# A gated convolution with a routed expert layer on one core: DVE's order at the end of the gate stage, the place of the raw output weights, and the entry into the first expert

## The chip, the cores and the metric

The kernel runs on one core of a Trainium2 chip. The metric is the device time of one execution in microseconds (us). TensorE is called PE, VectorE DVE, ScalarE ACT, GpSimd POOL, and SyncE SP; SP only issues transfers (DMAs).

## The reference

The input x holds 8 batches of 512 tokens with 256 features. Two layers follow each other, each with a normalised input and a normalised output that is added to its input. The first projects to 512 channels, runs two causal depthwise convolutions of 64 taps, gates each by the sigmoid of the other, and projects back. The second picks, for each batch and each of 16 experts, the 64 tokens with the highest probability, and runs a gated two-layer network on them.

```python
z = jnp.einsum('bth,eh->bet', x, w_in) + b_in[None, :, None]
za, zb = (z[:, :h, :], z[:, h:, :])
ca = _causal_dw_conv(za, w_a, b_a)
cb = _causal_dw_conv(zb, w_b, b_b)
cat = jnp.concatenate([ca * sigmoid(cb), cb * sigmoid(ca)], axis=1)
return jnp.einsum('bet,he->bth', cat, w_out) + b_out[None, None, :]
...
router_logits = jax.nn.silu(hidden_states @ router_w1) @ router_w2
expert_probs = jax.nn.softmax(router_logits.transpose(0, 2, 1), axis=-1)
expert_weights, token_indices = jax.lax.top_k(expert_probs, cap)
expert_inputs = jax.vmap(lambda h, i: h[i])(hidden_states, token_indices)
gate = jax.nn.silu(jnp.einsum('becd,edf->becf', expert_inputs, w1))
value = jnp.einsum('becd,edf->becf', expert_inputs, w2)
expert_out = jnp.einsum('becf,efd->becd', gate * value, w3)
...
x = x + _layernorm(attn(_layernorm(x)))
x = x + _layernorm(ffn(_layernorm(x)))
```

## The kernel before

Every engine runs its own program, written out by hand in the order in which it runs; semaphores are the only links. The stages follow each other on PE: projection of the 8 batches (up to about 63 us), convolution in 16 chunks of 16 channels (64 to 123 us), gate stage in 16 steps of 256 tokens (123 to 219 us), its drain and the choice of tokens (219 to 256 us), 16 experts (256 to 546 us), and the last normalisation. Products that need full precision are made of three: each operand is split into a rounded part and a rest (`hi`, `lo`), and `three` (L610) multiplies hi by hi, hi by lo and lo by hi.

**The output weights.** `x_region` is one buffer of eight tiles of 1024 columns. Batches of x pass through tiles 0 to 3 in turn (`XRING` = 4), so batches 4 to 7 are the last in them. `raw_wout`, the raw output weights, lies in tile 0. SP loads it (L372) once batch 4 has been turned by PE and read by DVE; PE turns it at the end of the projection (`turn_wout`, L659, which raises `wout_T`). The convolution's weights (`hankel`) come in a ring of `HRING` = 4 slots of two tiles each: slot 0 is tiles 4 and 5, slot 1 tiles 6 and 7, slot 2 tiles 0 and 1, slot 3 tiles 2 and 3. For each slot SP clears two corners from a tile of zeros (L383) and loads three pieces (L377). A semaphore for each pair of slots counts the cleared corners, and PE waits for both slots of a pair before it starts the chunk of the first of them. All of SP's issues go through one queue in the order of the program, so whatever SP waits for holds up what is written behind it.

**The drain of the gate stage.** A unit u of 256 tokens goes from engine to engine: `bias_y`, `stats_y`, `stats_done(u, 0)` on DVE; an inverse square root on POOL (L477); `add_residual`, `partial_x1`, `stats_done(u, 1)` on DVE; POOL again; `shift_of_h` on DVE; `norm_h` on ACT; `turn_h` on PE; `keep_hT` on ACT; `route1` on PE (L774); `router_sigmoid` on ACT (L1021); `activate_router` on DVE (L1324); `route2` on PE (L782). `route1(u + 1)` waits for `activate_router(u)`. Beside this DVE searches the highest logits, eight at a time: `search(0, lo, hi)` runs steps of the search over the first half of the tokens (known early), 23 in all, and `search(1, ...)` those over the second half, whose first step waits for `route2` of the last unit. Each step takes one of MAX, MAX_INDEX and MATCH_REPLACE (L1339, L1341, L1344). The order is the list of calls in `drain`. PE runs transposes of an identity matrix in between (`keep_busy`, L730), whose result nobody reads.

**The entry into the first expert.** POOL gathers the tokens of expert 0 with four indirect DMAs of 128 rows (L548), then those of expert 1 with four more. PE turns two gathers at a time (`turn_first(0)`, `turn_first(1)`, L847); ACT rounds each half of 256 token columns (`round_first`, L1083) and DVE takes the rest (`split_first`, L1479). `gate_value(0, 0, ...)` then multiplies gate and value weights of the first two of four blocks of hidden features with all 512 token columns, 24 matmuls in four groups, and `turn_rows(1, 1)` (L856) turns the tokens of expert 1. `gate_mm` and `value_mm` tell ACT and DVE that a group is done.

## Time and profile before

| | us |
|---|---|
| median of 3 runs (lowest, highest) | 592.49 (592.15, 593.11) |
| the profiled execution, its own time | 589.82 |
| its span in the profile | 588.0 |
| PE busy, share of the span | 520.6, 89% |
| DVE busy, share of the span | 365.2, 62% |
| chain that ended last, by engine | PE 67%, issue 12%, DVE 10%, POOL 5%, DMA 3% |

The chain that ended last is followed back from the last instruction, at each step to what released it; "issue" in it is time in which an engine waited for nothing that the profile shows. Idle time of an engine that is not on that chain costs nothing. PEclk is the granted clock of PE as a share of its full speed: 1.00 is 2.4 GHz and 0.50 is 1.2 GHz. Matmuls overlap each other, so that the distance from one start to the next is what one costs in a row of them, and not its own duration. The profiled execution is 2.67 us shorter than the median of the runs.

### The profile page before, as it was taken

To read this page: it belongs to the slowest core of one execution; us is meant where nothing else is said; L and a number is where in the kernel's file an instruction comes from. 1 tells how busy PE (TensorE), PEld (TensorE's weight loads), DVE (VectorE), ACT (ScalarE), POOL (GpSimd) and SP (SyncE) were. 2 spreads that over 40 slices of the span, in tenths; PEclk is the share of its full clock that TensorE was granted. 3 is DMA by queue.
4 is the path that set the end of the run, shared out by engine and by line. 5 is a ranking of instruction groups with operands and counts; after the bars stand their busy time and mean duration, and the time that the engine had idled before them with its cause. 6 is when DMAs were issued, how large, how long until landed. Compare 5 with 4: busy or idle time off the path is not lost.

```text
span 588.0 us, 10712 instructions
## 1 busy us (share of the span) xinstructions
PE 520.6 (89%) x3670; PEld 461.3 (78%) x3670; DVE 365.2 (62%) x825; ACT 295.6 (50%) x504; POOL 256.0 (44%) x239
## 2 busy tenths in 40 slices
PE   7999899999999996769999999999999999999200
PEld 5788899988788874647888989888999888899200
DVE  5987435349899995954854456655455655453394
ACT  3555545444455542524655554655555665544064
POOL 1334000002222221546076666676666676633676
PEclk9999999999999998798999999999999999999755
DMA  9471698523434336116365566765566675413875
GB/s 241 135 166 33 151 254 234 157 73 101 125 116 135 123 117 222 65 46 196 118 157 118 115 163 165 178 161 117 110 164 162 177 169 116 102 23 37 174 246 205
DMA packets 64643, 83.33 MB, mean 142 GB/s; under 512 B 9824, under 2 KB 51680, under 8 KB 63584
## 3 DMA queue, kind: packets, MB, share of 16 engines
q1 hardware_dynamic: 51648, 65.30, 36.7%
q0 software_dynamic: 12288, 16.79, 16.2%
q10 hardware_dynamic: 672, 0.79, 0.5%
q8 instruction: 21, 0.34, 0.2%
q14 instruction: 14, 0.11, 0.1%
HBM read 60.44 MB, written 21.36 MB: 139 GB/s over the span
## 4 chain that ended last, share of the span: by engine, by line
PE 67%; issue 12%; DVE 10%; POOL 5%; DMA 3%; ACT 1%; SPq 1%; POOLq 0%; ACTq 0%; DVEq 0%
PE ps L610 51%; PE ps L720 9%; POOL rstd L477 3%; PE ps L856 2%; DVE bn L1160 1%; PE ps L755 1%; DVE fin_bn L1525 1%; DMA ffn_sum<-yrow,rowT 1%; DMA x_region<-in_L_attn_x 1%; DVE idx L1341 1%; DVE fin_scal L1535 1%; DMA x_region<-zeros 1%; PE ps L620 1%; DVE zw L1339 1%; PE ps L774 1%
## 5 line engine op out<-in xcount | busy, mean ns | idle before, releaser
L1489 DVE TENSOR_TENSOR hid<-ps,silu 128x512 f32<-128x512 f32 x64 | 44.3, 692 | 114.6 <-PE ps L610 101.8
L477 POOL TENSOR_TENSOR rstd<-vare,mhalf 128x2 f32<-128x2 f32 (+1 forms) x40 | 30.4, 760 | 191.8 <-DVE vare L1173 191.8
L610 PE MATMUL ps<-rT_hi,w_hi 128*128 128x512 f32 x256 | 100.7, 394 | 1.4 <-DVE rT_lo L1479 1.4
L610 PE MATMUL ps<-rT_lo,w_hi 128*128 128x512 f32 x256 | 100.3, 392 | 0.0
L610 PE MATMUL ps<-rT_hi,w_lo 128*128 128x512 f32 x256 | 100.1, 391 | 0.0
L556 POOL DMA_INDIRECT ffn_sum<-yrow,sidx x48 | 78.0, 1625 | 46.9 <-ACT yrow L1104 39.5
L610 PE MATMUL ps<-w_hi,hid_hi 128*128 128x256 f32 x256 | 73.6, 287 | 0.0
L610 PE MATMUL ps<-w_lo,hid_hi 128*128 128x256 f32 x256 | 72.4, 283 | 0.0
L610 PE MATMUL ps<-w_hi,hid_lo 128*128 128x256 f32 x256 | 72.4, 283 | 0.0
L1090 ACT ACTIVATE silu<-ps 128x512 f32<-128x512 f32 x64 | 38.3, 599 | 54.4 <-PE ps L610 54.4
L548 POOL DMA_INDIRECT stage<-ffn_tokens,gidx x48 | 53.8, 1120 | 21.1 <-issue 11.0
L755 PE MATMUL ps<-woutT,zw 128*128 128x256 f32 x256 | 60.3, 380 | 1.0 <-DVE zw L1293 1.0
L720 PE MATMUL ps<-zw,x_region 128*64 128x64 f32 x1024 | 57.9, 276 | 1.8 <-DVE zw L1247 1.0
L720 PEld LDWEIGHTS ps<-zw,x_region 128*64 128x64 f32 x1024 | 57.7, 206 | 2.1 <-DVE zw L1247 1.2
L610 PEld LDWEIGHTS ps<-rT_hi,w_hi 128*128 128x128 f32 x256 | 48.5, 189 | 11.5 <-DVE rT_lo L1479 1.8
L610 PEld LDWEIGHTS ps<-rT_hi,w_lo 128*128 128x128 f32 x256 | 48.4, 189 | 10.3
L610 PEld LDWEIGHTS ps<-rT_lo,w_hi 128*128 128x128 f32 x256 | 48.6, 190 | 9.4
L1459 DVE TENSOR_TENSOR w_lo<-stage,w_hi 128x1024 fp32r<-128x1024 f32 x44 | 53.6, 1218 | 0.0
L755 PEld LDWEIGHTS ps<-woutT,zw 128*128 128x128 f32 x256 | 47.2, 190 | 7.2 <-issue 1.4
L610 PEld LDWEIGHTS ps<-w_lo,hid_hi 128*128 128x128 f32 x256 | 49.1, 192 | 0.0
L610 PEld LDWEIGHTS ps<-w_hi,hid_lo 128*128 128x128 f32 x256 | 49.1, 192 | 0.0
L610 PEld LDWEIGHTS ps<-w_hi,hid_hi 128*128 128x128 f32 x256 | 49.1, 192 | 0.0
(160 smaller groups left out, 975.4 us busy)
## 6 DMA issues: line engine op xcount, KB each, us to landing
stage<-in_L_ffn_w SPq DMA_DIRECT2D x48, 512.0 KB, 5.1
x_region<-hankel_rows SPq DMA_DIRECT2D x16, 512.0 KB, 5.1
x_region<-in_L_attn_x SPq DMA_DIRECT2D x8, 512.0 KB, 4.3
x_region<-hankel_rows SPq DMA_DIRECT2D x32, 128.0 KB, 5.6
zw<-in_L_attn_x SPq DMA_DIRECT2D x16, 256.0 KB, 2.6
ffn_sum<-zeros SPq DMA_DIRECT2D x16, 256.0 KB, 2.5
ffn_tokens<-zw SPq DMA_DIRECT2D x16, 256.0 KB, 2.2
stage<-ffn_sum SPq DMA_DIRECT2D x8, 512.0 KB, 5.7
```

The source lines that it names most:

```text
L477: pool.tensor_tensor(rstd[k][s][:, 0:n], vare[k][s][:, 0:n], mhalf[:, 0:n], ALU.pow).then_inc(rstd_done, 1)
L548: pool.indirect_dma_start(out=rows[s][:, k, :], out_offset=None, in_=h_dram, in_offset=bass.IndirectOffsetOnAxis(ap=numbers[:, k:k + 1], a ...
L556: pool.indirect_dma_start(out=acc_dram, out_offset=bass.IndirectOffsetOnAxis(ap=numbers[:, k:k + 1], axis=0), in_=yrow[s][:, k, :], in_off ...
L610: op = pe.matmul(o, a, m, start=n == 0, stop=n == len(todo) - 1)
L620: op = pe.transpose(ps[:, 2 * s + k, i * P:(i + 1) * P], x_in[b % XRING][:, i, k * P:(k + 1) * P], ident[:, :])
L720: op = pe.matmul(ps[a * BLK:(a + 1) * BLK, 2 * s + g, c * W:(c + 1) * W], hankel[s][:, :, a * PAIRS + cc], zw[:, a, 0:W, q * PAIRS + cc], ...
L755: op = pe.matmul(ps[:, 4, i * D:(i + 1) * D], gated[s][:, c, i * P:(i + 1) * P], woutT[:, c, :], start=c == 0, stop=c == CB - 1)
L774: op = pe.matmul(ps[:, 5, 0:STOK], rw1_sb[:, k, :], hT[:, k, :], start=k == 0, stop=k == DB - 1)
L856: op = pe.transpose(ps[:, k, i * P:(i + 1) * P], rows[s][:, i, k * P:(k + 1) * P], ident[:, :])
L1090: act.activation(silu[f % 2][:, :], ps[:, 2 + 2 * (f % 2), :], ACT.Silu).then_inc(silu_ready, 1)
L1459: op = dve.tensor_tensor(lo[s][:, :, :], raw[s], hi[s][:, :, :].bitcast(F32), ALU.subtract)
L1489: dve.tensor_tensor(hid[f % 2][:, :], ps[:, 3 + 2 * (f % 2), :], silu[f % 2][:, :], ALU.mult).then_inc(hid_ready, 1)
```

## The change

Three things are changed.

1. `raw_wout` lies in tile 2 in place of tile 0 (`WOUT_SLOT` = 2). Its load waits for batch 6 to be turned and read, and not for batch 4, and the wait for `wout_T` stands before slot 3 is filled, and no longer before slot 2.
2. The calls in DVE's `drain` stand in another order. No call is added or removed.
3. The first two blocks of the first expert's gate and value products are made with half of the token columns at a time (`first_gate_value`). The first half of the columns is multiplied for block 0 ahead of `turn_first(1)`, and for block 1 behind it. `split_first(0)` raises a semaphore of its own, `first_lo`. `keep_busy(3)` ahead of it becomes `keep_busy(8)`.

```diff
+WOUT_SLOT = 2
...
-    raw_wout = xr_view(0, DB * C2).rearrange("p (k e) -> p k e", e=C2)
+    raw_wout = xr_view(WOUT_SLOT * TILE4, DB * C2).rearrange("p (k e) -> p k e", e=C2)
...
-        sp.wait_ge(xT_ready, XRING + 1)
-        sp.wait_ge(x_bn, XRING + 1)
+        sp.wait_ge(xT_ready, XRING + WOUT_SLOT + 1)
+        sp.wait_ge(x_bn, XRING + WOUT_SLOT + 1)
         sp.dma_start(raw_wout, w_out.rearrange("(k p) e -> p k e", p=P)).then_inc(wout_in, 16)
...
             if q == HRING // 2:
                 sp.wait_ge(xT_ready, B)
                 sp.wait_ge(x_bn, B)
+            if q == HRING - 1:
                 sp.wait_ge(wout_T, 1)
             clear_corners(q)
             load_chunk(q, q)
...
+        def first_gate_value(f, half):
+
+            pe.wait_ge(w12_lo_ready, 1)
+            pe.wait_ge(first_lo if half == 0 else rlo_ready, 1)
+            at = slice(f * P, (f + 1) * P)
+            part = slice(half * T // 2, (half + 1) * T // 2)
+            for n, (hi, lo) in enumerate(((w1_hi[0], w1_lo[0]), (w2_hi[0], w2_lo[0]))):
+                op = three(ps[:, 2 + 2 * f + n, part], [(hi[:, k, at], lo[:, k, at], rT_hi[0][:, k, part], rT_lo[0][:, k, part])
+                                                        for k in range(DB)])
+                if half == 1:
+                    op.then_inc((gate_mm, value_mm)[n], 1)
...
         turn_first(0)
-        keep_busy(3)
+        keep_busy(8)
+        first_gate_value(0, 0)
         turn_first(1)
-        gate_value(0, 0, range(FB // 2))
+        first_gate_value(1, 0)
+        first_gate_value(0, 1)
+        first_gate_value(1, 1)
         turn_rows(1, 1)
         gate_value(0, 0, range(FB // 2, FB))
...
-            activate_router(NS - 4)
-            search(0, 4, 5)
+            search(0, 4, 6)
             add_residual(NS - 2, 0)
             partial_x1(NS - 2, 0)
+            stats_done(NS - 2, 1)
             bias_y(NS - 1, 1)
-            stats_done(NS - 2, 1)
+            shift_of_h(NS - 2, 0)
             stats_y(NS - 1, 1)
-            activate_router(NS - 3)
             stats_done(NS - 1, 0)
-            shift_of_h(NS - 2, 0)
-            search(0, 5, 6)
+            activate_router(NS - 4)
+            search(0, 6, 7)
             add_residual(NS - 1, 1)
             partial_x1(NS - 1, 1)
-            search(0, 6, 7)
             stats_done(NS - 1, 1)
-            activate_router(NS - 2)
+            activate_router(NS - 3)
             search(0, 7, 8)
             shift_of_h(NS - 1, 1)
-            search(0, 8, 18)
+            activate_router(NS - 2)
+            search(0, 8, 17)
             activate_router(NS - 1)
-            search(0, 18, SEARCH)
+            search(0, 17, SEARCH)
...
-            if half == 1:
-                op.then_inc(rlo_ready, 1)
+            op.then_inc(first_lo if half == 0 else rlo_ready, 1)
```

SP's queue at slots 1 to 3 of the convolution's weights before. Rows `x_region<-zeros` are corners, and rows `x_region<-hankel_rows` pieces of a slot.

```order
L383 DMA x_region<-zeros 32x1024 x2
L377 DMA x_region<-hankel_rows 32x1024
L377 DMA x_region<-hankel_rows 64x2048
L377 DMA x_region<-hankel_rows 32x1024
L383 DMA x_region<-zeros 32x1024 [waits wout_T,x_bn,xT_ready]
L383 DMA x_region<-zeros 32x1024
L377 DMA x_region<-hankel_rows 32x1024
L377 DMA x_region<-hankel_rows 64x2048
L377 DMA x_region<-hankel_rows 32x1024
L383 DMA x_region<-zeros 32x1024 x2
L377 DMA x_region<-hankel_rows 32x1024
```

The same place now.

```order
L384 DMA x_region<-zeros 32x1024 x2
L378 DMA x_region<-hankel_rows 32x1024
L378 DMA x_region<-hankel_rows 64x2048
L378 DMA x_region<-hankel_rows 32x1024
L384 DMA x_region<-zeros 32x1024 [waits x_bn,xT_ready]
L384 DMA x_region<-zeros 32x1024
L378 DMA x_region<-hankel_rows 32x1024
L378 DMA x_region<-hankel_rows 64x2048
L378 DMA x_region<-hankel_rows 32x1024
L384 DMA x_region<-zeros 32x1024 [waits wout_T]
L384 DMA x_region<-zeros 32x1024
L378 DMA x_region<-hankel_rows 32x1024
```

The wait for `wout_T` has moved from the corners of slot 2 behind the pieces of slot 2, to the corners of slot 3.

DVE's queue at the start of the drain before, from the statistics of unit 14's output on. The row that waits for `rsig_ready` is `activate_router(12)`, the rows that wait for `y_rstd` begin `add_residual(14)`.

```order
L1173 TENSOR_SCALAR vare00<-mv00 128x2 [waits y_stats]
L1324 TENSOR_TENSOR zw<-ps,zw 128x256 [waits r2_ready,rsig_ready]
L1341 MAX_INDEX idx<-zw 128x8 [waits top_step0]
L1304 SCALAR_TENSOR_TENSOR x_region<-zw,rstd00 128x256 [waits xres_loaded0,y_rstd]
L1304 SCALAR_TENSOR_TENSOR x_region<-zw,rstd00 128x256
L1160 BN_STATS bn601<-x_region 128x6 [waits x1_ready]
L1160 BN_STATS bn601<-x_region 128x6
```

The same place now, and behind it the place to which `activate_router(12)` has gone (the rows between are the rest of unit 14 and the statistics of unit 15).

```order
L1190 TENSOR_SCALAR vare00<-mv00 128x2 [waits y_stats]
L1358 MAX_INDEX idx<-zw 128x8 [waits top_step0]
L1361 MATCH_REPLACE zw<-zw 128x256 [waits top_step0]
L1321 SCALAR_TENSOR_TENSOR x_region<-zw,rstd00 128x256 [waits xres_loaded0,y_rstd]
L1321 SCALAR_TENSOR_TENSOR x_region<-zw,rstd00 128x256
L1177 BN_STATS bn601<-x_region 128x6 [waits x1_ready]
```

```order
L1184 BN_AGGR mv10<-bn610 128x2 [waits y_bn]
L1184 BN_AGGR mv10<-bn610 128x2
L1190 TENSOR_SCALAR vare10<-mv10 128x2 [waits y_stats]
L1341 TENSOR_TENSOR zw<-ps,zw 128x256 [waits r2_ready,rsig_ready]
L1356 MAX zw<-zw 128x8 [waits top_step0]
L1321 SCALAR_TENSOR_TENSOR x_region<-zw,rstd10 128x256 [waits xres_loaded1,y_rstd]
```

`activate_router(12)` stood ahead of `add_residual(14)`, and stands now behind the output statistics of unit 15.

PE's queue at the first expert before: the second gather, the three idle transposes, and the other two gathers stand ahead of the first product.

```order
L847 MATMUL ps<-ident,stage 128x128 [waits first_gathered1]
L847 MATMUL ps<-ident,stage 128x128
L730 MATMUL ps<-ident 128x128 x3
L847 MATMUL ps<-ident,stage 128x128 [waits first_gathered2]
L847 MATMUL ps<-ident,stage 128x128
L847 MATMUL ps<-ident,stage 128x128 [waits first_gathered3]
L847 MATMUL ps<-ident,stage 128x128
L610 MATMUL ps<-rT_hi0,w1_hi0 128x512 [waits w12_lo_ready,rlo_ready]
L610 MATMUL ps<-rT_lo0,w1_hi0 128x512
```

The same place now, and behind the first twelve matmuls of 256 columns the turn of the second half.

```order
L849 MATMUL ps<-ident,stage 128x128 [waits first_gathered1]
L849 MATMUL ps<-ident,stage 128x128
L732 MATMUL ps<-ident 128x128 x8
L612 MATMUL ps<-rT_hi0,w1_hi0 128x256 [waits first_lo,w12_lo_ready]
L612 MATMUL ps<-rT_lo0,w1_hi0 128x256
L612 MATMUL ps<-rT_hi0,w1_lo0 128x256
```

```order
L612 MATMUL ps<-rT_hi0,w2_lo0 128x256
L849 MATMUL ps<-ident,stage 128x128 [waits first_gathered2]
L849 MATMUL ps<-ident,stage 128x128
L849 MATMUL ps<-ident,stage 128x128 [waits first_gathered3]
L849 MATMUL ps<-ident,stage 128x128
L612 MATMUL ps<-rT_hi0,w1_hi0 128x256 [waits first_lo,w12_lo_ready]
```

Twelve matmuls on the first half stand ahead of the last two gathers, and twelve more behind them wait for the first half alone.

## Rows read from the trace of the kernel before

**Rows 1.** Timeline of PE, 60 to 130 us: start us, us, engine, instruction [idle before it, and releaser].
```profile
61.02 0.28 PE L610 MATMUL ps<-win_lo,xT_hi 128*128 128x256 f32 x1
61.14 0.28 PE L610 MATMUL ps<-win_hi,xT_lo 128*128 128x256 f32 x1
...
63.98 7.40 PE L720 MATMUL ps<-zw,x_region 128*64 128x64 f32 x128 [0.97 <-DVE zw L1247]
72.24 50.55 PE L720 MATMUL ps<-zw,x_region 128*64 128x64 f32 x896 [0.86 <-DMA x_region<-zeros]
```

**Rows 2.** Timeline of SP's DMA issues, 20 to 110 us.
```profile
33.56 0.37 SPq L372 DMA_DIRECT2D x_region<-in_L_attn_w_out  x1
...
63.11 1.14 SPq L383 DMA_DIRECT2D x_region<-zeros  x2
```

**Rows 3.** Timeline, PE's turn of the seventh batch of x.
```profile
45.17 1.03 PE L620 MATMUL ps<-ident,x_region 128*128 128x128 f32 x8
```

**Rows 4.** DMA view, 40 to 76 us: busy tenths in 40 slices of 0.9 us.
```profile
DMA  9899974200000000000000000019697999989998
```

**Rows 5.** Timeline of the drain, 209 to 254 us: POOL and DVE.
```profile
221.24 0.70 POOL L477 TENSOR_TENSOR rstd<-vare,mhalf 128x2 f32<-128x2 f32 x1 [1.94 <-DVE vare L1173]
...
224.93 0.43 DVE L1324 TENSOR_TENSOR zw<-ps,zw 128x256 f32<-128x256 f32 x1 [3.77 <-ACT zw L1021]
...
230.41 0.88 DVE L1304 SCALAR_TENSOR_TENSOR x_region<-zw,rstd 128x256 f32<-128x256 f32 x2 [0.34 <-POOL rstd L477]
...
234.86 0.42 DVE L1324 TENSOR_TENSOR zw<-ps,zw 128x256 f32<-128x256 f32 x1 [2.10 <-ACT zw L1021]
...
240.61 0.42 DVE L1324 TENSOR_TENSOR zw<-ps,zw 128x256 f32<-128x256 f32 x1 [0.34 <-ACT zw L1021]
...
243.20 0.41 DVE L1339 MAX8 zw<-ps 128x8 f32<-128x256 f32 x1
```

**Rows 6.** The same timeline: ACT and PE.
```profile
227.02 0.38 ACT L1021 ACTIVATE zw<-ps 128x256 f32<-128x256 f32 x1 [1.48 <-PE ps L774]
...
229.72 1.09 ACT L1004 ACTIVATE zw<-x_region,nmr,rstd 128x256 f32<-128x256 f32 x2 [2.31 <-DVE nmr L1317]
...
232.33 2.07 PE L774 MATMUL ps<-zw,rw_sb 128*128 128x256 f32 x4
...
235.88 2.02 PE L730 MATMUL ps<-ident 128*128 128x128 f32 x17
...
239.03 1.13 PE L774 MATMUL ps<-zw,rw_sb 128*128 128x256 f32 x4 [0.69 <-ACT zw L1010]
...
243.67 10.33 PE L730 MATMUL ps<-ident 128*128 128x128 f32 x66 [1.69 <-DVE zw L1339]
```

**Rows 7.** Stretches: length, busy time of PE, PEld, DVE, ACT, POOL; PEclk, DMA share, GB/s.
```profile
232.00:234.00 2.00, 2.00 (x7) 1.38 (x5) 0.72 (x5) 0.28 (x1) 0.70 (x1) 0.50 1.00 317
...
244.00:248.00 4.00, 4.00 (x20) 3.85 (x19) 3.79 (x16) 2.43 (x4) 4.00 (x2) 0.50 0.00 0
248.00:252.00 4.00, 4.00 (x35) 3.77 (x34) 3.83 (x15) 0.00 (x0) 2.92 (x2) 0.96 0.02 4
...
262.00:263.00 1.00, 0.69 (x2) 0.29 (x2) 0.69 (x1) 0.07 (x1) 0.85 (x1) 0.50 0.45 131
```

**Rows 8.** Timeline of the first expert's entry, 252 to 285 us: POOL, DVE and PE.
```profile
260.66 0.94 POOL L548 DMA_INDIRECT stage<-ffn_tokens,rowT  x1 [0.30 <-issue]
...
262.10 0.69 DVE L1479 TENSOR_TENSOR rT_lo<-ps,rT_hi 128x512 fp32r<-128x512 f32 x1 [4.40 <-ACT rT_hi L1083]
...
263.46 0.69 PE L847 MATMUL ps<-ident,stage 128*128 128x128 f32 x2 [0.61 <-DMA stage<-ffn_tokens,rowT]
...
265.65 0.95 POOL L548 DMA_INDIRECT stage<-ffn_tokens,rowT  x1 [0.30 <-issue]
...
272.65 1.04 PE L856 MATMUL ps<-ident,stage 128*128 128x128 f32 x8
```

**Rows 9.** Chain that ended last, in order of time: start us, us, what.
```profile
265.56 7.25 PE ps L610 x24
```

More of the change, by code:

```diff
@@ L275, in sandwich_kernel @@
     first_gathered = [sem(f"first_gathered{k}") for k in range(NK)]
-    first_T = sem("first_T"); first_hi = sem("first_hi")
+    first_T = sem("first_T"); first_hi = sem("first_hi"); first_lo = sem("first_lo")
     rT_ready = sem("rT_ready"); rhi_ready = sem("rhi_ready"); rlo_ready = sem("rlo_ready")
```

## The prediction

> **What bounds the kernel now.** I read the chain of waits first, then the three places that the change touches on the timelines of PE, SP, DVE and ACT, and the granted clock by stretches.
>
> The convolution is bound by PE, with one hole: after two chunks (63.98 to 71.38 us) PE stands idle 0.86 us, until the last corners of the second pair of slots have landed, and then runs without a wait to its end [rows 1]. Those corners are late because SP issues nothing for slots 2 and 3 until the output weights are turned, at 63.11 [rows 2].
>
> The drain is a race of two lines. One is DVE's own work, the other the path of each unit through the router (ACT, PE, DVE in turn). DVE waits for the router's sigmoid three times, 3.77, 2.10 and 0.34 us, and 0.34 us for an inverse square root [rows 5]. From 240.61 on it works without a wait, so whatever brings forward the search's second half (243.20) moves all that follows: the choice of tokens, the gathers, the experts.
>
> At the first expert PE is the end again. The last gather of expert 0 reaches it at 263.46, and the first product starts 2.10 us later, at 265.56, after the transpose, ACT's rounding and DVE's rest. The 24 matmuls last until 272.65, where the tokens of expert 1 are turned [rows 8, 9]. From there PE has work without a gap for all experts. The first half of the columns is ready long before that: DVE's rest of it starts at 262.10 and ends at 262.79 [rows 8].
>
> **Part 1, the output weights.** Their load goes out once batch 6 is turned, at 46.20 (45.17 + 1.03) in place of 33.56, so 12.6 us later [rows 2, 3]. SP's queue holds the corners and pieces of slots 0 and 1 behind it. Before, the transfers of that whole group were done at about 47.2 (eight busy slices of 0.9 us from 40), 13.6 us after the issue [rows 4]; now that is 59.8, ahead of the convolution's start at 63.98, and the weights themselves are needed only at the projection's end. Cover: 4 us; if it were gone, each us would be lost on PE. Slot 2 is now issued behind slot 1 and lands some 5 us later (half of what two slots and the weights took), about 65, needed at 71.38. The corners of slot 3 go out at 63.11 as the first thing. Before, the 9.13 us from there to the end of the wait (72.24) held seven issues, two corners and three pieces of slot 2 and then these two corners [rows 1, 2]; now they hold two, and need be only 0.86 us shorter. The 0.86 us go, and nothing follows late: gain 0.85. Bounds: 0 (the corners' counter still holds PE) and 0.86.
>
> **Part 2, DVE's order.** No instruction is added. `add_residual(14)` was ready when POOL ended at 221.94, but stood behind `activate_router(12)`, which waited until 224.93 [rows 5]. Now that wait has work in front of it. Between 224.93 and 230.41 DVE did, in 5.48 us with 0.34 idle, what the new order does from 221.16 (224.93 less its wait) on, except for two router products of 0.43 [rows 5]: about 4.3 us, and up to 5.4 with waits for two square roots of 0.70 that have less cover now. So `activate_router(12)` comes at 225.5 to 226.5; I take 226.5, 1.6 us later than before.
>
> What waits for it: route1(13) and the sigmoid of unit 13, which started 2.09 us after it (227.02) [rows 5, 6], so now at 228.6. `norm_h(14)` follows on ACT after its 0.38, at 229.0, where before it waited for DVE until 229.72. `shift_of_h(14)` is ahead of time. From `norm_h(14)` to `activate_router(14)` it was 5.14 us (229.72 to 234.86), with a route1 of 2.07 us at a granted clock of 0.50, the 1.2 GHz level; the same four matmuls took 1.13 us at 239.03 [rows 5 to 7]. So `activate_router(14)` comes at 234.1 with that clock, or 233.1 without. The next round, to `activate_router(15)`, was 5.75 us and stays. Behind it stood five search steps, 2.59 us to the second half of the search, now six, about 3.05 [rows 5]. Second half of the search: 234.1 + 5.75 + 3.05 = 242.9, or 241.9, in place of 243.20. Gain 0.3 to 1.3.
>
> The clock decides. Before, PE paused some 3.8 us between route1(13), done by 227.0, and the turn of unit 14, for which `norm_h(14)` ended at 230.8 [rows 6]. The new order puts route2(12) and route1(13) into the pause, leaving two of some 2.0 and 1.4 us. That makes a fall less likely, and I take 0.95, nearer to the upper end.
>
> **Part 3, half of the columns.** PE's time for a matmul of 256 columns in a row of them is 0.12 us at full clock (61.02 to 61.14) [rows 1], and by half the clock 0.24. Two halves of 24 matmuls cost 48 x 0.12 = 5.8 us at full clock; the 24 whole ones took 7.09 because the clock stood at 0.50 for the first of them: it had fallen by 262 [rows 7 to 9].
>
> Full clock: block 0 on the first half from 262.85 (when the rest is done) for 1.44, to 264.3. The four transposes of the second half take about 0.45, to 264.75; ACT and DVE follow, as before, and the second half is ready some 1.6 us later, at 266.35. PE does block 1 on the first half meanwhile (to 266.2). Then 24 x 0.12 = 2.9, to 269.25. Against 272.65 that is a gain of 3.4.
>
> Low clock: block 0 takes 2.9, to 265.75; the transposes reach the last gather at about 266.2; 2.10 us later, 268.3, the second half is ready, block 1 is done, and 2.9 at full clock give 271.2. Gain 1.45.
>
> The next wait is for the tokens of expert 1: its last gather is issued at 265.65, 4.99 us after the last of expert 0 (260.66), so it reaches PE at about 268.45 (263.46 + 4.99) [rows 8]. That is ahead of 269.25 by 0.8 us and takes nothing. I take 2.8: the five more idle transposes fill the hole before the first half (to about 262.3), and block 0 follows without a pause, where before PE had two transposes for each gather, one in 1.25 us (4.99 by 4). They cost nothing: PE had no other work until 262.79.
>
> A rule speaks against that. Row first: from 243.67 on PE ran nothing but 66 of these transposes, at a granted clock of 0.50 in 244 to 248, and the clock rose to 0.96 in 248 to 252 [rows 6, 7]. The Trainium skill's page "TensorE: Matmul & The Clock Gate", section "Part 4: PE-mode transpose", says that transposes do not count as PE's activity in the same way, and that full speed does not set in on them. The trace disagrees here, for the clock did rise on transposes alone. By the rule the eight would hold nothing, which is the first rival below.
>
> **Sum.** 0.85 + 0.95 + 2.8 = 4.6 us. The three lie one after the other on the chain, with PE or DVE busy without a gap behind each, so they add. The profiled execution took 589.82, which becomes 585.2; it is 2.67 us under the median, and for that 592.49 - 4.6 = 587.9.
>
> **The rivals.**
> - The clock is low at block 0 of the first half, as it was at 262 [rows 7]. Part 3 is then 1.45, the sum 3.25, the time 589.2. For it: before, the clock had fallen by just then, and the five transposes are only 0.6 us of work. Against it: PE has twice the work there. Chance 0.25.
> - The low clock in the drain comes later, on the 17 idle transposes between route2(14) and the turn of unit 15, which are on the path of `activate_router(15)`. They take 2.02 us at full clock [rows 6], 4.0 at half. Part 2 is then 0.95 - 2.0 = -1.05, the sum 2.6, the time 589.9 (591.2 with the first rival as well). For it: PE still pauses here. Chance 0.12.
> - Parts 1 and 2 do not do what they say: the corners' shared counter, or another wait of the router, gives the old time. Only 2.8 is left: 589.7. Chance 0.07.
> - Slower: a matmul of half the columns does not overlap the next, and costs its own 0.28 us [rows 1] and not 0.12. Then 48 x 0.28 = 13.4, and PE reaches expert 1 at 262.85 + 13.4 + 0.45 = 276.7, 4.05 us late; with parts 1 and 2 that is +2.25, or 594.7. It decides from 0.23 us on (272.65 + 1.8 - 263.3 = 11.15, by 48). Against it: the rows at 61 us are of the same three products and overlap. Chance 0.04. The same page, section "Back-to-back issue gap", says that weight load and matmul set the distance together; the rows at 61 us have a load for each matmul as well and show 0.12, so this adds nothing to the sum.
>
> **How the numbers follow.** My forecast has 0.47, the rest above 0.48, and 0.05 is left for no change. A measurement of this kernel tells about 0.2%, 1.2 us, from nothing. The first three rivals are faster by more, except where the first two come together (591.2, 0.02 taken from them): faster 0.89, same 0.07, slower 0.04. Range: the best bounds, 0.86 + 1.3 + 3.4 = 5.55, give 586.9, and 0.6 more for the spread of the runs (592.15 to 593.11) 586.3; on the other side 589.9 and the same spread with part of the double case give 590.9.
>
> **What would show it.** Part 1: PE without idle time between the second and third chunk. Part 2: no wait ahead of `add_residual(14)`; `activate_router(12)` near 225.6 (226.5 less part 1), and the second half of the search 1.8 us earlier than 243.20. Part 3: matmuls of 256 columns at 0.12 us from about 261, and the turn of expert 1's tokens some 4.6 us earlier than 272.65. The prediction is wrong if PE waits for slot 0 or 1 of the convolution, if the granted clock is 0.50 on the idle transposes before unit 15, or if the products of the first half last 2.9 us.

## The result and the profile after

The changed kernel takes 584.43 us (median of 4 runs, 584.32 to 584.76), the kernel before beside it 592.80 (592.15 to 594.60): ratio 0.9855, 95% interval 0.9832 to 0.9877. It is faster by 8.4 us, where 4.6 were forecast, and the time lies 1.9 us under the range. Two executions of more than 1290 us, one of the kernel before and one of e2, are left out of all numbers below.

The profiled execution of the changed kernel took 584.32 us (span 582.5), that of the kernel before 589.82 (588.0). Between these two traces lie 5.5 us. The other 2.9 us lie between the execution of the kernel before that was profiled and its median (592.80 - 589.82 = 2.98); the changed kernel's profiled execution is at its median (584.43 - 584.32 = 0.11).

The convolution, on PE's timeline (start us, us, engine, line, instruction; the last of the three lines is the kernel before) and on that of SP's DMA issues:

```profile
63.95 57.76 PE L722 MATMUL ps<-zw,x_region 128*64 128x64 f32 x1024 [0.96 <-DVE zw L1264]
121.64 2.25 PE L746 MATMUL ps<-ident,zw 128*128 128x128 f32 x16
```
```profile
122.72 2.25 PE L744 MATMUL ps<-ident,zw 128*128 128x128 f32 x16
```
```profile
46.21 0.37 SPq L373 DMA_DIRECT2D x_region<-in_L_attn_w_out  x1
...
63.02 1.14 SPq L384 DMA_DIRECT2D x_region<-zeros  x2
```

The load of the output weights goes out at 46.21, and the convolution is one piece: the hole of 0.86 us [rows 1] is gone, and PE did not wait for slot 0 or 1 either. The turn of the gate's columns comes at 121.64, before at 122.72: 1.08 us. The convolution itself, from its first matmul to that turn, takes 57.69 us in place of 58.74. That is 1.05 us less and not 0.86: in the unbroken row 128 matmuls take 7.21 us (57.69 by 8), and ahead of the hole they take 7.40 to the end of the last one [rows 1], so a break in the row costs another 0.19 beside the idle time.

The drain, DVE's timeline:

```profile
225.20 0.42 DVE L1341 TENSOR_TENSOR zw<-ps,zw 128x256 f32<-128x256 f32 x1
...
228.27 0.42 DVE L1341 TENSOR_TENSOR zw<-ps,zw 128x256 f32<-128x256 f32 x1
...
231.63 0.42 DVE L1341 TENSOR_TENSOR zw<-ps,zw 128x256 f32<-128x256 f32 x1 [2.30 <-ACT zw L1038]
...
237.39 0.42 DVE L1341 TENSOR_TENSOR zw<-ps,zw 128x256 f32<-128x256 f32 x1 [1.18 <-ACT zw L1038]
...
240.50 0.41 DVE L1356 MAX8 zw<-ps 128x8 f32<-128x256 f32 x1
```

These are `activate_router` of units 12 to 15 and the search's second half. The waits of 3.77, 2.10 and 0.34 us [rows 5] have become none, 2.30 and 1.18, and the second half comes at 240.50 in place of 243.20. Of these 2.70 us the convolution gave 1.08, the drain 1.62. On PE:

```profile
225.68 0.71 PE L784 MATMUL ps<-zw,rw_pad 128*128 128x128 f32 x4 [1.94 <-DVE zw L1341]
...
228.71 0.66 PE L768 MATMUL ps<-ident,zw 128*128 128x128 f32 x4 [1.45 <-ACT zw L1021]
...
230.05 1.13 PE L776 MATMUL ps<-zw,rw_sb 128*128 128x256 f32 x4 [0.24 <-ACT zw L1027]
...
232.66 2.02 PE L732 MATMUL ps<-ident 128*128 128x128 f32 x17
```

The pause is split into 1.94 and 1.45 us. The four matmuls of route1(14) take 1.13 us, not 2.07 [rows 6], and the 17 idle transposes 2.02. The granted clock did not fall here: it is 1.00 in every stretch from 218 to 242 us.

The first expert, PE's timeline:

```profile
258.27 0.44 PE L849 MATMUL ps<-ident,stage 128*128 128x128 f32 x2 [0.94 <-DMA stage<-ffn_tokens,rowT]
258.54 1.04 PE L732 MATMUL ps<-ident 128*128 128x128 f32 x8
260.27 0.36 PE L612 MATMUL ps<-rT_hi,w_hi 128*128 128x256 f32 x1 [0.69 <-DVE rT_lo L1495]
260.47 0.28 PE L612 MATMUL ps<-rT_lo,w_hi 128*128 128x256 f32 x1
260.58 0.28 PE L612 MATMUL ps<-rT_hi,w_lo 128*128 128x256 f32 x1
...
261.78 0.60 PE L849 MATMUL ps<-ident,stage 128*128 128x128 f32 x4
...
263.89 0.36 PE L612 MATMUL ps<-rT_hi,w_hi 128*128 128x256 f32 x1
...
266.82 1.04 PE L858 MATMUL ps<-ident,stage 128*128 128x128 f32 x8
```

The 48 half matmuls stand 0.12 us apart. Block 0 of the first half covers the landing of the last gather and outlasts it: that gather is issued at 257.94, before it reached PE 2.80 us after its issue (260.66 to 263.46 [rows 8]), which would be 260.74 here, and PE turns it only behind block 0, at 261.78. The turn of expert 1's tokens comes at 266.82, before at 272.65 [rows 8]: 5.83 us, of which 3.13 arose here. From there on the changed kernel is 0.33 us longer (582.5 - 266.82 against 588.0 - 272.65). 1.08 + 1.62 + 3.13 - 0.33 = 5.50, the difference of the traces.

The granted clock over the whole stretch from the drain to the first expert (length, busy time of PE, PEld, DVE, ACT and POOL, PEclk, DMA share, GB/s), before and then after:

```profile
218.00:266.00 48.00, 32.03 (x180) 25.38 (x179) 32.41 (x125) 16.51 (x27) 20.09 (x17) 0.85 0.34 110
```
```profile
218.00:266.00 48.00, 34.36 (x223) 28.82 (x224) 32.30 (x122) 16.87 (x28) 21.63 (x19) 0.96 0.35 112
```

### The profile page after: what moved, and what is told of

It reads as the page before. It is cut to its first block, busy times and chain, and to the rows that moved or that the text cites. A ratio compares the mean times of both kernels' runs of the same rounds, so it can differ in the third digit from the quotient of the medians.

```text
span 582.5 us, 10773 instructions
## 1 busy us (share of the span) xinstructions
PE 517.6 (89%) x3699; PEld 461.0 (79%) x3699; DVE 365.5 (63%) x825; ACT 295.2 (51%) x504; POOL 256.6 (44%) x239
## 4 chain that ended last, share of the span: by engine, by line
PE 67%; issue 13%; DVE 9%; POOL 5%; ACT 2%; DMA 2%; POOLq 0%; ACTq 0%; DVEq 0%
PE ps L612 51%; PE ps L722 10%; POOL rstd L479 4%; PE ps L858 2%; DMA ffn_sum<-yrow,rowT 1%; DVE bn L1177 1%; DVE fin_bn L1540 1%; DVE fin_scal L1550 1%; DVE idx L1358 1%; PE ps L622 1%; DVE zw L1356 1%; PE ps L635 1%; DVE zw L1361 1%; DVE stage L1556 1%; PE ps L757 1%
## 5 line engine op out<-in xcount | busy, mean ns | idle before, releaser
L612 PE MATMUL ps<-rT_hi,w_hi 128*128 128x512 f32 (+1 forms) x264 | 101.6, 385 | 0.8 <-DVE rT_lo L1495 0.7
L612 PE MATMUL ps<-rT_lo,w_hi 128*128 128x512 f32 (+1 forms) x264 | 101.2, 383 | 0.0
L612 PE MATMUL ps<-rT_hi,w_lo 128*128 128x512 f32 (+1 forms) x264 | 101.1, 383 | 0.0
L612 PEld LDWEIGHTS ps<-rT_hi,w_lo 128*128 128x128 f32 x264 | 49.6, 188 | 9.7
```

Of the source, the lines that this page charges most:

```text
L612: op = pe.matmul(o, a, m, start=n == 0, stop=n == len(todo) - 1)
```

## The experiments

Every trace is read with the same three distances, which leave out when the convolution began (63.5 to 65.7 us in the executions). **W** is PE's wait in the convolution. **D** is the drain: from the start of the turn of the gate's columns, the first work behind the convolution, to the start of the search's second half. **X** is from there to the turn of expert 1's tokens. The clock is PEclk in 218 to 266 us.

| Run | What | Time us (range) | W | D | X | Clock |
|---|---|---|---|---|---|---|
| before | as profiled | 589.82 | 0.86 | 120.48 | 29.45 | 0.85 |
| after | as profiled | 584.32 | - | 118.86 | 26.32 | 0.96 |
| e1 | kernel before | 592.67 (589.29-594.41) | 1.55 | 120.43 | 30.66 | 0.85 |
| e2 | part 1 alone | 591.59 (590.71-594.52) | - | 122.13 | 30.64 | 0.81 |
| e3 | part 2 alone | 592.40 (588.22-594.39) | 1.28 | 122.25 | 30.20 | 0.82 |
| e4 | part 3 alone | 590.23 (587.53-591.31) | 0.69 | 121.88 | 26.35 | 0.86 |
| e5 | without part 1 | 586.70 (586.19-589.03) | 1.22 | 119.01 | 26.33 | 0.93 |
| e6 | without part 2 | 589.38 (587.73-590.90) | - | 122.92 | 27.35 | 0.79 |
| e7 | without part 3 | 588.11 (587.10-589.45) | - | 118.94 | 29.25 | 0.86 |
| e8 | changed kernel | 584.73 (583.79-585.41) | - | 118.93 | 26.27 | 0.96 |
| e9 | e6, drain pause filled | 585.49 (583.85-587.63) | - | 119.29 | 26.30 | 0.93 |
| e10 | before, pauses filled | 587.38 (586.62-588.27) | 0.24 | 119.34 | 27.62 | 0.93 |
| e11 | after, no idle transposes | 586.68 (586.32-588.52) | - | 118.90 | 28.69 | 0.90 |
| e12 | after, router step earlier | 585.02 (584.19-586.64) | - | 118.22 | 27.23 | 0.89 |
| e13 | after, all pauses filled | 585.68 (585.09-585.82) | - | 118.91 | 27.45 | 1.00 |
| e14 | before, all pauses filled | 588.83 (588.21-589.38) | 0.87 | 119.40 | 28.72 | 1.00 |
| e15 | e12 and e13 | 585.20 (584.74-585.91) | - | 118.31 | 27.49 | 1.00 |
| e16 | e15, fewer in the search | 584.87 (583.76-585.68) | - | 118.31 | 26.32 | 1.00 |
| e17 | changed kernel | 585.50 (583.78-587.20) | - | 120.18 | 27.29 | 0.82 |

**The kernel before again, and each part alone** (e1 to e4; the hunks of the change for `WOUT_SLOT`, for `drain` and for `first_gate_value` by themselves):

```diff
# e2
-    raw_wout = xr_view(0, DB * C2).rearrange("p (k e) -> p k e", e=C2)
+    raw_wout = xr_view(WOUT_SLOT * TILE4, DB * C2).rearrange("p (k e) -> p k e", e=C2)
# e3
-            activate_router(NS - 4)
-            search(0, 4, 5)
+            search(0, 4, 6)
...
# e4
-        keep_busy(3)
+        keep_busy(8)
+        first_gate_value(0, 0)
```

> The kernel before, unchanged, profiled once more. Open is why the two traces differ by 5.5 us and the timed runs by 8.4. Theory clock: the executions of this kernel differ in how long PE's granted clock stands at 0.50 in the drain and at the first expert, and the profiled one was a good one; a new trace then shows about 591 us, with more time at 0.50 there and the other stages as before. Rival elsewhere: the slower executions lose their time in another stage (the loads at the start, the experts or the end), with the clock in the drain as before. Rival profile: the trace is again at 588 and only runs without a profile take 592.

> Part 1 alone (raw output weights in tile 2). By the traces the convolution loses its wait and ends 1.1 us earlier: faster by 1.1 us, ratio about 0.998. Rival: part 1 also moves transfers from 34 to 40 us to 47 to 56 us, and what it gains in the convolution is more, up to 3 us, in executions in which the corners land later than in the one profiled; then the ratio is near 0.994.

> Part 2 alone (DVE's order in the drain). By the traces the second half of the search starts 1.5 us earlier, with PE's granted clock at 1.00 in all of the drain: ratio about 0.997. Theory clock: it gains more than that against the timed runs of before, 3 to 4 us (ratio about 0.994), since it takes away the low clock there, which lasts longer in most executions than in the one profiled. Rival elsewhere: 1.5 us and no more.

> Part 3 alone (half of the columns first). By the traces 3.1 us between the first gather and the turn of expert 1's tokens: ratio about 0.995. Theory clock: between 3 and 4.5 us, since a low clock at the first expert lasts longer in most executions of before than in the one profiled. Rival elsewhere: 3.1 us and no more.

The kernel before, in 34 more executions on that chip, lay between 589.38 and 594.91 us, median 593.18: the profiled 589.82 was one of its fastest. Time goes with the mean granted clock: an execution at 0.961 took 589.73, those at 0.942 took 594.14 or more. Ratios of the parts (e2 to e4) to it are 0.9990 (0.9969 to 1.0012), 0.9990 (0.9963 to 1.0017) and 0.9956 (0.9933 to 0.9978): alone, parts 1 and 2 can't be told from nothing. By medians, against 593.18, the three gain 1.6, 0.8 and 3.0 us, 5.3 and not 8.4 (by the ratios 3.8 and 8.6; the expectation of e5 below has 1.2 for part 1).

The trace of e1 is 2.1 us longer than that of before: W by 0.69, X by 1.21, where the clock stood at 0.50 from 260 to 270 us and before from 262 to 268, and D not at all.

The traces of the parts show why they gain less alone. Part 1 took the wait away, and D became 122.13: the clock stayed low in the drain for longer, and the 17 idle transposes took 3.38 us there, 2.02 before [rows 6]. Part 2 alone split the pause, and the clock still fell, against what e3 expected (PE of e3):

```profile
227.15 0.71 PE L782 MATMUL ps<-zw,rw_pad 128*128 128x128 f32 x4 [1.94 <-DVE zw L1324]
...
230.27 1.11 PE L766 MATMUL ps<-ident,zw 128*128 128x128 f32 x4 [1.45 <-ACT zw L1004]
...
232.08 2.07 PE L774 MATMUL ps<-zw,rw_sb 128*128 128x256 f32 x4
...
236.09 3.31 PE L730 MATMUL ps<-ident 128*128 128x128 f32 x17
```

The 17 idle transposes took 3.31 us and delayed unit 15: D was 122.25 with the new order alone, 1.8 us more than in e1. The second rival, which did not show in the changed kernel's trace, does occur.

**One part left out at a time** (e5 to e7), and the changed kernel again (e8). The edits undo one hunk each:

```diff
# e5
-    raw_wout = xr_view(WOUT_SLOT * TILE4, DB * C2).rearrange("p (k e) -> p k e", e=C2)
+    raw_wout = xr_view(0, DB * C2).rearrange("p (k e) -> p k e", e=C2)
# e6
-            search(0, 4, 6)
+            activate_router(NS - 4)
+            search(0, 4, 5)
...
# e7
-        keep_busy(8)
-        first_gate_value(0, 0)
+        keep_busy(3)
```

> The changed kernel without part 1 (the raw output weights are back in tile 0). Alone, part 1 measured 1.2 us, part 2 0.8, part 3 3.0, which make 5.0, and the three together took 8.4 off. Theory that parts 2 and 3 keep the granted clock up together: the time rises by PE's wait in the convolution alone, 0.7 to 1.5 us, to 585.1 to 586.0, the clock stays 1.00 from the drain to the first expert, and the executions lie within 1 us of each other. Rival, that part 1 shifts the program against the chip and the clock is an accident: the clock falls to 0.50 somewhere in the drain or at the first expert again, the time rises to 587 to 589, and the executions lie 3 us or more apart.

> The changed kernel without part 2 (DVE's drain in the order of before). Theory that the order takes PE's long pause out of the drain and so holds the clock there: the pause of some 3.8 us ahead of the turn of unit 14 is back, the granted clock is 0.50 at route1(14) or later in the drain, the time rises by 2.5 to 4 us, to 587 to 588.5, and the executions spread over 2 us or more. Rival, that the order is worth only its DVE time (0.95 as predicted, 0.8 as measured alone): 585.2 to 585.5.

> The changed kernel without part 3 (24 whole matmuls for the first blocks, three idle transposes ahead). Theory of the sum with the clock: part 3 is worth the 3.1 us of the trace, and another 0 to 1.5 where the clock falls between the gathers; the time is 587.5 to 589, with some executions apart. Rival, that most of the surplus of the three together sits in part 3 (it alone removes the low clock at the first expert): 589 to 591. Rival, that part 3 is worth only what it measured alone: 587.4.

> The changed kernel once more, beside the others. If the order and the half columns hold the clock by themselves, the executions lie within 1 us of 584.4 and the trace shows 1.00 from 220 to 268. If the first four runs were a lucky phase, some executions lie 2 us or more above and the median is 585 to 587.

Against e8 (584.73), leaving a part out costs 2.0, 4.65 and 3.4 us: 10.0 together, where alone they gain 5.3. The runs of e5 to e8 spread over 1.6 to 3.2 us each, so the 10.0 is not clear of 8.4. e5 lies above the 585.1 to 586.0 expected of it: in its trace the gate's columns are turned 2.08 us later than in e8, of which 1.22 is the wait, 0.39 the rest of the convolution, and 0.47 a later start of it (it starts at 63.5 to 65.7 us in the traces with part 1 and at 63.6 to 64.5 in those without). Part 2 is the one that differs most, 0.8 alone and 4.65 with the others. Without it D is 4.0 us longer, with the pause of 3.88 us back and the clock down behind it (PE of e6):

```profile
229.67 1.12 PE L768 MATMUL ps<-ident,zw 128*128 128x128 f32 x4 [3.88 <-ACT zw L1021]
...
231.47 2.07 PE L776 MATMUL ps<-zw,rw_sb 128*128 128x256 f32 x4
...
235.49 3.67 PE L732 MATMUL ps<-ident 128*128 128x128 f32 x17
```

**The clock by itself** (e9, e10). e9 is e6, and e10 the kernel before, with idle transposes in PE's pauses and nothing else:

```diff
# e9, e10
         route1(NS - 3)
+        for _ in range(28):
+            pe.transpose(ps[:, 0, 0:P], ident[:, :], ident[:, :])
         turn_h(NS - 2, 0)
# e10, in turn_first, behind each gather's turn
+                keep_busy(10 if i == NK - 1 else 4)
...
-        keep_busy(3)
         turn_first(1)
```

> The changed kernel without part 2, as before, but PE fills its long pause in the drain (3.88 us ahead of the turn of unit 14) with 28 idle transposes. DVE's order is the old one. Without the fill it took 589.38, with part 2 584.73: part 2 is worth 4.65 there, and predicted was 0.95. Theory that most of this is the granted clock that falls behind the pause: with the fill the four matmuls of route1(14) take 1.13 and not 2.07 us, the 17 idle transposes 2.0 and not 3.7, the second half of the search comes at 241.5 to 242 in place of 244.46, and the time is 586 to 587. Rival, that it is DVE's order itself: no change, 589.4, the search's second half at 244.5, with the clock up.

> The kernel before with none of the three parts, but PE's pauses are filled with idle transposes: 28 ahead of the turn of unit 14 in the drain, four behind the turn of each gather of expert 0 and ten behind the last (in place of the three between the halves). Theory that the 8.4 us of the change are about 5 us of shorter path and 3 to 4 us of clock: executions of the kernel before lie between 589.3 (mean granted clock 0.955 to 0.961) and 595.3 (0.942), and with the clock held the median comes to 588 to 590, the executions within 2 us of each other. Rival, that transposes do not hold the clock: 593 as before, and the same spread. Rival, that they get in the way of the turns: slower, 594 to 595.

Both took less time than was expected of them. 28 idle transposes took 3.9 of the 4.65 us of part 2 (589.38 to 585.49), with DVE's old order. In the kernel before, idle transposes alone took 6.0 us off (593.40 to 587.38; ratio 0.9910, 0.9884 to 0.9935), and the executions now lie within 1.7 us, where they lay 4.8 us apart. PE of e10:

```profile
226.34 3.22 PE L822 MATMUL ps<-ident 128*128 128x128 f32 x28
230.39 0.66 PE L766 MATMUL ps<-ident,zw 128*128 128x128 f32 x4 [0.82 <-ACT zw L1007]
...
231.73 1.13 PE L774 MATMUL ps<-zw,rw_sb 128*128 128x256 f32 x4 [0.24 <-ACT zw L1013]
...
234.34 2.02 PE L730 MATMUL ps<-ident 128*128 128x128 f32 x17
```

**The eight idle transposes of part 3** (e11):

```diff
         turn_first(0)
-        keep_busy(8)
         first_gate_value(0, 0)
```

> The changed kernel without the eight idle transposes ahead of the first half's products. Theory that they hold the clock there: the clock falls to 0.50 at the first half's products, block 0 takes 2.9 and not 1.4 us, the time is 586 to 587. Rival, that the products of half of the columns do that by themselves, since they follow 1.3 us after the second turn: no change, 584.7. The rule that transposes are no activity for the clock would give that too.

```profile
260.56 0.55 PE L612 MATMUL ps<-rT_hi,w_hi 128*128 128x256 f32 x1 [1.56 <-DVE rT_lo L1494]
260.91 0.41 PE L612 MATMUL ps<-rT_lo,w_hi 128*128 128x256 f32 x1
261.13 0.41 PE L612 MATMUL ps<-rT_hi,w_lo 128*128 128x256 f32 x1
...
263.26 1.06 PE L849 MATMUL ps<-ident,stage 128*128 128x128 f32 x4
```

Without them the clock was 0.50 at block 0, its matmuls stood 0.21 us apart, it took 2.70 us (260.56 to 263.26) in place of 1.51 (260.27 to 261.78 after), X grew by 2.4 us and the time by 1.95. So the eight hold the clock in the traces of after and e8. They do not always: in e12 and e17, which have them too, it was 0.50 at block 0. The Trainium skill's page "TensorE: Matmul & The Clock Gate", section "Part 4: PE-mode transpose", says that transposes do not count as PE's activity in the same way; by that e11 would be as fast as e8 and e10 as slow as e1. e10 (587.38 against 593.40) and e11 (586.68 against 584.73) disagree with it here.

**The router's step earlier** (e12), since DVE waits 2.30 and 1.18 us for the router and PE 1.94 us for DVE:

```diff
             bias_y(NS - 1, 1)
+            activate_router(NS - 4)
             shift_of_h(NS - 2, 0)
             stats_y(NS - 1, 1)
             stats_done(NS - 1, 0)
-            activate_router(NS - 4)
```

> The changed kernel with activate_router(12) moved up in DVE's drain, from behind the inverse square root of unit 15's output (where it stood 2.5 us with its sigmoid ready) to right behind the bias of unit 15's output. PE waits 1.94 us for it at 225.68. Theory that the router's path is the longer line of the drain (DVE waits 2.30 and 1.18 us for it in activate_router(14) and (15)): the search's second half comes 0.8 to 1.5 us earlier than 240.68, the time is 583.2 to 583.9. Rival, that DVE then lacks work ahead of unit 15's statistics and it comes out the same: 584.7. Rival, that the pauses on PE move and the clock falls in the drain: 586 or more.

D is 0.7 us shorter, but X 1.0 us longer than in e8: the first half's products ran at a clock of 0.50 (258 to 260 us), and the time is the same. It is not the 583.2 to 583.9 that e12 expected.

**The parts at a held clock** (e13, e14) and e12 with it (e15, e16). e14 adds fills in PE's other pauses to those of e10, and e13, e15 and e16 have theirs in the same pauses. Those in the drain, of 3 to 28 transposes each (where e14 has 28 the others have 8), are not shown here:

```diff
# e13 to e15
-            busy_after(top_step[1], n, 3)
+            busy_after(top_step[1], n, 5)
+        keep_busy(6)
         pe.wait_ge(pick_ready, 1)
...
-        keep_busy(16)
+        keep_busy(20)
         turn_first(0)
# e16 keeps busy_after(top_step[1], n, 3)
```

> The changed kernel with idle transposes in every pause of PE from the drain to the first expert (ten, eight, five, three, five and fourteen at the waits of the drain, five for each step of the search in place of three, six ahead of each turn of the choice, 20 in place of 16 ahead of the first gather, four behind its turn). Its granted clock was 1.00 already but for 242 to 246, which is the search and not on the path. Theory that nothing is left to win from the clock: 584.0 to 584.8, executions within 1 us. Rival, that idle transposes in front of real work delay it: 585 or more.

> The kernel before with none of the three parts and idle transposes in the same pauses as e13, besides those of e10. Theory that the clock still differed in e10 (0.50 in 256 to 258): with it held, 586.5 to 587.4, and the change is worth 2.0 to 2.7 us at a held clock; the terms of the sum that go by a clock of 0.50 (the rounds of the router, the 24 matmuls at the first expert) were too large for that case. Rival, that the sum holds at any clock: 588.5 to 589 (4.6 above e13).

> The changed kernel with activate_router(12) moved up as in e12, and idle transposes as in e13. In e12 the search's second half came 0.71 us earlier from the end of the convolution on, but the clock fell at 258 and the first products took 0.21 in place of 0.12 us each. Theory that the clock gave the gain back: 583.3 to 584.0, under both kernels. Rival, that the first expert is bound by the gathers and nothing follows: 584.7.

> e15 with three idle transposes for each step of the search, as in the changed kernel. Theory that the five delayed the turn of the choice by 1.2 us: the gathers come 1.2 us earlier against the search, the time is 583.6 to 584.2, 0.7 us under the changed kernel beside it. Rival, that the clock falls again in the search or at the first products: 584.7 or more.

> The changed kernel beside e16: 584.4 to 584.8, as in its ten executions so far.

Both kernels now ran at 1.00 through the whole stretch, e13 and then e14:

```profile
218.00:266.00 48.00, 42.30 (x324) 38.30 (x325) 31.76 (x120) 16.49 (x28) 20.88 (x17) 1.00 0.35 110
```
```profile
218.00:266.00 48.00, 41.91 (x316) 37.11 (x315) 32.54 (x126) 16.52 (x27) 19.85 (x17) 1.00 0.33 110
```

Five for each step of the search were too many: the 116 transposes of e13 end at 253.76, with the turn of the choice behind them, and the gathers came 1.2 us late in e13, e14 and e15 alike (e16, with three, has X = 26.32 again).

```profile
240.77 12.99 PE L732 MATMUL ps<-ident 128*128 128x128 f32 x116 [0.85 <-DVE zw L1367]
253.60 0.27 PE L845 MATMUL ps<-ident,zw 128*128 128x128 f32 x1
```

Between e13 and e14 that cancels. At a held clock the change is worth 588.83 - 585.68 = 3.15 us, between the 2.0 to 2.7 and the 4.6 that e14 names. By the distances: D 0.49 (119.40 - 118.91), X 1.27 (28.72 - 27.45), and in the convolution, with a wait of 0.87 there, 1.09 (58.79 - 57.70). So of 8.4 us some 3.2 are shorter paths, and the other 5.2 are left for the clock. The fills bear that out: they took 4.36 us off the kernel before (593.19 - 588.83), and 5.5 if the 1.2 of the late gathers are added.

e13, e15 and e16 lie above the times expected of them. e16 (584.87) and the changed kernel beside it (585.50) overlap, and no gain over the changed kernel is shown; against the kernel before e16's ratio is 0.9870 (0.9846 to 0.9894). In e17 the changed kernel lost its clock too, already behind the 1.94 us (PE of e17):

```profile
226.17 1.13 PE L784 MATMUL ps<-zw,rw_pad 128*128 128x128 f32 x4 [1.94 <-DVE zw L1341]
227.10 1.91 PE L776 MATMUL ps<-zw,rw_sb 128*128 128x256 f32 x4
...
262.59 0.42 PE L612 MATMUL ps<-rT_lo,w_hi 128*128 128x256 f32 x1
```

That execution took 587.20, the slowest of the 16 of the changed kernel. So the change does not rule the fall out, and as far as these traces go it makes it rarer. In the traces without fills the clock fell in the drain in all five with the old order (before, e1, e2, e4, e6: D 120.4 to 122.9) and in two of the seven with the order of the change (after, e3, e5, e7, e8, e11, e17): 122.25 in e3 and 120.18 in e17, 118.9 to 119.0 in the others.

## Why the prediction missed

The sign came as forecast, and the trace shows each of the three gains; the size did not: 8.4 us for 4.6.

**The step that failed most** is the last of the sum, "it is 2.67 us under the median, and for that 592.49 - 4.6 = 587.9". It carried a sum made on one fast execution over to the median unchanged, as if the 2.67 us stayed in the kernel. They did not stay: 2.98 us lie between profile and median before, 0.11 after. What varies from one execution to the next lies in the places that the change touches. With the old order D is 120.43 to 122.92, with the low clock in all five traces, and with the whole matmuls X is 29.25 to 30.66, both at the low clock; W is 0.24 to 1.55. Idle transposes alone took 6.0 us off the median and left 1.7 us between the executions in place of 4.8 (e10), so most of it was the clock. The three runs shown, 592.15 to 593.11, all lay above the profiled time; that gap was in view, and the range gave 0.6 us for the spread.

**Part 1**, 0.85 with 0.86 as its upper end: the wait went, and nothing followed late; 1.05 us in the traces, since the idle time leaves out the 0.19 that the break itself costs. The end was also one execution's wait. Seven traces without the part show 0.24 to 1.55 us (W in the table), with a convolution longer by W and another 0.19 to 0.39.

**Part 2**, 0.95 with 0.3 to 1.3: 1.62 us in the traces. The links held: `activate_router(12)` at 225.20, forecast near 225.6; from `activate_router(14)` to (15) 5.76 us, forecast 5.75; from there to the second half 3.11, forecast 3.05. The bounds failed. Both went by `activate_router(12)` at 226.5, the late one of "225.5 to 226.5"; with the 1.08 of the convolution added back it came at 226.28, and `norm_h(14)` 0.28 us behind the sigmoid's start in place of 0.38, which with smaller differences makes the 0.32 above the upper end. And both took the low clock at one route1 only. At a held clock the order is worth 0.49 us, and where the clock falls behind the old pause 4.0 (D of e6 and e8); alone, with the clock fallen on the 17 idle transposes, it lost 1.8 (D of e1 and e3). "That makes a fall less likely" names the largest effect of the part, and it was priced at one route1.

**Part 3**, 2.8 with 1.45 to 3.4: 3.13 us in the traces, between those ends; products at 0.12 us, block 0 at full clock, no wait for expert 1's tokens, and the eight transposes held the clock there (e11). That was in part luck, as e12 and e17 show. At a held clock in both kernels it is worth 1.27; the remainder is the 24 whole matmuls' low clock, which the term contained, as [rows 7] show it. The low end was off: in e11, with the clock at 0.50, X is 0.76 us shorter than before and not 1.45.

**"So they add"** failed: 5.3 alone, 8.4 together, and 10.0 left out one by one, which the runs do not tell from 8.4. At a held clock only the three together were run (3.15), so whether they add on the path alone is not shown. Through the clock they don't: the low clock that part 1 left in the drain lasted longer (e2), and part 2 alone met it in another place (e3). That each part moves PE's pauses, and with them what falls into the low clock, is the reading that fits; no run shows it by itself.

**The rivals.** The low clock at block 0 came up in one of the three traces of the changed kernel, and in e6, e11 and e12; the fall on the 17 idle transposes in e3, and with the old order in e2, e4 and e6. As rivals they were real, but each was priced as a loss against a kernel before whose own clock was taken as fixed. The slower rival is out: 0.12 us between half matmuls, not 0.28. What was absent is a case in which the clock gives more than the path.

**Open** is how the time of the slower executions of the kernel before divides among these places: none of it above 592 us was profiled. Nor does a run show why the low clock lasts longer in one execution than in the next.

## What to carry to other kernels

Where one engine waits on others for a few microseconds at a time, a single profiled execution shows one course of the clock among several: set its time against all the runs first, and if it is at their edge, price each term at both clocks. Before reordering work to shorten a path, fill the engine's pauses with idle work that nobody waits for; in the kernel before that gave 6.0 us without moving a call of the real work, and it separates what the path is worth from what the clock is worth. Fill less than the pause: here 116 transposes in the search cost 1.2 us, where 72 (e16) cost nothing.

## What was not expected of the hardware

Idle transposes alone changed the kernel before by 1% (ratio 0.9910). The low clock does not double a matmul's time in a row: those of 256 columns stood 0.21 us apart at 0.50 and 0.12 at 1.00. With 64 columns it cost next to nothing: behind the wait of e1 the clock was 0.50 for two microseconds, and the profile counts 40 matmuls of the convolution in them, as at 1.00. The 896 behind the wait took 50.64 us up to the turn of the gate's columns (72.62 to 123.26), in the trace of before, where the clock stayed at 1.00, 50.48 (72.24 to 122.72).

```profile
74.00:76.00 2.00, 2.00 (x40) 2.00 (x40) 1.26 (x2) 0.00 (x0) 0.00 (x0) 0.50 1.02 238
76.00:78.00 2.00, 2.00 (x41) 2.00 (x40) 0.12 (x1) 1.49 (x3) 0.00 (x0) 0.65 1.06 254
78.00:80.00 2.00, 2.00 (x40) 2.00 (x39) 1.38 (x2) 0.26 (x1) 0.00 (x0) 1.00 1.03 238
```
